# A four-layer graph network in one launch: the LSTM state's two parts added on GpSimd, edge sums and a wait moved

## The diff under test

There are three edits. GpSimd writes `hl_sum` = `hl_hi` + `hl_lo` tile by tile, as soon as the group's last LSTM item is done, and the second normalization adds that one tensor to X in place of the two parts. `hl_sum` takes the same memory as `hl_hi`. The sums over the edges' weights (four pairs of matmuls and, on VectorE, two products and two reductions) go from just before the first normalization into the fourth tile of the first layer's second matmul stage. TensorE starts the first LSTM item after 15 of the 16 tiles of the convolution, and waits for the sixteenth before the last gate of the second item.

```diff
+        hl_sum, = stage(("hl_sum", [P, TOK], F32))
...
             # GpSimd
+            for c in range(T):
+                pool.wait_ge(s["h_done"], NTH[4, 3, c // 4, 0] + 1)
+                lo, hi = hl_lo[:, cols(c, W)].bitcast(F32), hl_hi[:, cols(c, W)].bitcast(F32)
+                pool.tensor_tensor(hl_sum[:, cols(c, W)], hi, lo, ALU.add).then_inc(s["hl_sum"], 1)
...
             # VectorE, stats2
                 dve.bn_stats(st2[:, cols(t, 6)], O[:, cols(t, W)]).then_inc(s["stat2"], 1)
-            over(dve, T, 0, stats2)
+                if isinstance(t, int) and t == 3:
+                    dve.wait_ge(s["setup_pe"], 3)
+                    for e in range(EB):
+                        link(dve.tensor_tensor(ttr[:, :], bank[7][:, e * N:(e + 1) * N], dstc[:, e, :], ALU.mult))
+                        link(dve.tensor_reduce(lacol[:, e:e + 1], ttr[:, :], AX_X, ALU.add), "adje")
+            over(dve, T, 0, stats2, 4)
...
             # VectorE, before norm("1")
-            dve.wait_ge(s["setup_pe"], 3)
-            for e in range(EB):
-                link(dve.tensor_tensor(ttr[:, :], bank[7][:, e * N:(e + 1) * N], dstc[:, e, :], ALU.mult))
-                link(dve.tensor_reduce(lacol[:, e:e + 1], ttr[:, :], AX_X, ALU.add), "adje")
...
             # VectorE, add2
-                dve.tensor_tensor(v, x, pairs(hl_lo, t, u % (GRP // PAIR)).bitcast(F32), ALU.add).then_inc(s["tmp_ready"], 1)
-                dve.wait_ge(s["tmp_ready"], t + (T + 1))
-                return dve.tensor_tensor(v, v, pairs(hl_hi, t, u % (GRP // PAIR)).bitcast(F32), ALU.add)
+                r = u % (GRP // PAIR)
+                dve.wait_ge(s["hl_sum"], t + (2 - r))
+                return dve.tensor_tensor(v, x, pairs(hl_sum, t, r), ALU.add)
...
             # TensorE, layer2; the same lines go from before norm("1")
+                if isinstance(t, int) and t == 3:
+                    pe.wait_ge(s["dch"], at["srct"])
+                    for e in range(EB):
+                        for m in range(NB):
+                            ins = mm(bank[7][:, e * N:(e + 1) * N], srct[:, m, e * P:(e + 1) * P], adjs[:, m, :],
+                                     m == 0, m == NB - 1)
+                    ins.then_inc(s["setup_pe"], 1)
+            over(pe, T, 0, layer2, 4)
...
             # TensorE, lstm
+                    if k == 1 and gate == 3:
+                        pe.wait_ge(s["z1_copied"], T)
+                        pe.wait_ge(s["z1_low"], T)
...
-            pe.wait_ge(s["z1_copied"], T)
-            pe.wait_ge(s["z1_low"], T)
+            pe.wait_ge(s["z1_copied"], T - 1)
+            pe.wait_ge(s["z1_low"], T - 1)
```

More of the change, by code:

```diff
@@ L189, in build_program @@
                   "z1_copied", "z1_low", "gates_ready", "gates_read", "prod", "c_done", "tc_ready", "h_new",
-                  "h_high", "h_done"]
+                  "h_high", "h_done", "hl_sum"]
         names += ["xs_a", "q_pe", "k_pe", "v_pe", "q_hi", "k_hi", "q_lo", "k_lo", "v_c", "stk00", "stk01", "stk10", "stk11", "s_done",
@@ L1162, in layer2 @@
                     ins.then_inc(s["w2_done"], 1)
-            over(pe, T, 0, layer2)
+                if isinstance(t, int) and t == 3:
[6 more added lines that the diff above has]
+            over(pe, T, 0, layer2, 4)
             def norm(r):
@@ L1179, in norm @@
                 over(pe, T, 1, body, 8, unroll=4)
[L1180 to L1185, removed]
             pe.wait_ge(s["o_stored"], T)
```

## What the kernel has to compute

```python
x = layernorm(x + L0(x, adj))   # A_hat @ x, two linear layers, each with a batchnorm over all tokens
x = layernorm(x + L1(x, adj))   # two graph convolutions, then windowed LSTMs (below)
x = layernorm(x + L2(x))        # attention with 4 heads, masked by adj
x = layernorm(x + L3(x, adj))   # attention over 256 edges; scores get log(adj[src, dst] + 1e-8)

def L1(...):
    h = relu(adj @ (x @ Wg0 + bg0)); h = relu(adj @ (h @ Wg1 + bg1))
    for p in 1, 2, 3, 4:        # an LSTM of p steps over each window of p nodes,
        last = lstm(h in windows of p nodes)   # gates: W_ih @ x_t + W_hh @ h + bias
        h[last node of each window] = last
    return h
```

## Baseline

| what | before |
|---|---|
| time of three runs, median (lowest to highest) | 926.97 us (923.82 to 927.01) |
| the profiled execution: its time / its span in the trace | 926.02 us / 924.2 us |
| mean granted TensorE clock | 0.969 |
| busy: TensorE / VectorE / ScalarE / GpSimd | 831.4 / 673.1 / 636.0 / 150.1 us |
| chain that ended last: TensorE / VectorE / ScalarE / issue | 59% / 17% / 12% / 9% |
| first layer's second matmul stage (around the edge sums) | about 74 to 108 us |
| VectorE's four edge-sum operations (L645, L646) | 110.20 to 112.03 us, 0.42 us each |
| LSTM, first matmul to last write of `hl_lo` | 240.75 to 492.7 us |
| second normalization, first add on | 495.15 us |

### Profiler output for the unedited kernel

How to read it: one execution, slowest core, us unless ns; L and a number is a source line. 1 busy time by engine, 2 the same in 40 slices (tenths; PEclk the granted TensorE clock), 3 DMA queues, 4 the chain that set the end, 5 groups by cost and what they waited for, 6 DMA issues and landing times.

```text
span 924.2 us, 17241 instructions
## 1 busy us (share of the span) xinstructions
PE 831.4 (90%) x4880; PEld 638.0 (69%) x4880; DVE 673.1 (73%) x1679; ACT 636.0 (69%) x1454; POOL 150.1 (16%) x226
## 2 busy tenths in 40 slices
PE   5998798988899899999995768999999988997996
PEld 4663336988678789997782226666766653997995
DVE  5338886767698878877668957888888866456674
ACT  2556595555897776876554648999999979442576
POOL 1000001110000201000000024555444410112110
PEclk9998999999999999999997989999999999998898
DMA  4251001000000000000000026665555500000023
GB/s 103 77 188 71 0 0 46 1 0 1 24 1 1 23 1 1 1 1 0 1 1 0 0 65 142 138 137 121 121 120 121 130 2 0 1 0 1 24 69 91
DMA packets 37793, 42.20 MB, mean 46 GB/s; under 512 B 5360, under 2 KB 23920, under 8 KB 37232
## 3 DMA queue, kind: packets, MB, share of 16 engines
q1 hardware_dynamic: 36320, 41.17, 17.8%
q10 hardware_dynamic: 1296, 0.42, 0.3%
q0 software_dynamic: 128, 0.00, 0.0%
HBM read 12.21 MB, written 4.19 MB: 18 GB/s over the span
## 4 chain that ended last, share of the span: by engine, by line
PE 59%; DVE 17%; ACT 12%; issue 9%; SPq 1%; DVEq 1%; DMA 1%; ACTq 1%
PE bank L1114 56%; ACT ring L1022 4%; PE bank L1336 2%; DVE ring L672 2%; ACT hl_hi L959 2%; DVE pts L765 1%; DVE ring L731 1%; ACT y_hi L979 1%; DVE hl_lo L717 1%; DVE ring L707 1%; DVE ring L747 1%; DVE X L634 1%; SPq L388 1%; DVE hl_hi L715 1%; ACT ring L940 1%
## 5 line engine op out<-in xcount | busy, mean ns | idle before, releaser
L1002 ACT ACTIVATE ring<-bank,bl 128x512 f32<-128x512 f32 (+1 forms) x252 | 154.3, 650 | 58.6 <-PE bank L1114 57.9
L1022 ACT ACTIVATE ring<-ring,den 128x256 f32<-128x256 f32 x256 | 127.4, 501 | 15.8 <-DVE den L747 15.6
L747 DVE CUSTOM_DVE_ANT_0 ring<-bank,mbias 128x256 f32<-128x256 f32 x256 | 96.3, 418 | 28.1 <-PE bank L1114 28.1
L1114 PE MATMUL bank<-hl_hi,w_hi 128*128 128x512 f32 (+1 forms) x252 | 93.7, 372 | 5.1 <-DVE hl_lo L717 2.8
L1114 PE MATMUL bank<-hl_lo,w_hi 128*128 128x512 f32 (+1 forms) x252 | 93.4, 371 | 0.0
L1114 PE MATMUL bank<-hl_hi,w_lo 128*128 128x512 f32 (+1 forms) x252 | 93.2, 370 | 0.0
L438 POOL COPY ring<-X 128x512 f32 (+1 forms) x48 | 31.6, 659 | 322.8 <-PE bank L1114 197.7
L1336 PE MATMUL bank<-ident,ring 128*128 128x128 f32 x512 | 78.2, 276 | 4.6 <-DVE pts L765 1.7
L482 POOL CAST stk<-spl 32x1024 fp32r<-32x1024 f32 x64 | 66.1, 1033 | 92.1 <-DVE spl L783 82.6
L1114 PE MATMUL bank<-stk 128*128 128x256 f32 x256 | 71.9, 364 | 8.0 <-DVE den L747 6.3
L1114 PE MATMUL bank<-ring,cent 128*128 128x512 f32 x96 | 55.0, 660 | 19.4 <-DVE ring L733 9.1
(11 more groups left out here) (213 smaller groups left out, 2151.1 us busy)
## 6 DMA issues: line engine op xcount, KB each, us to landing
stk<-spl SPq DMA_DIRECT2D x192, 128.0 KB, 2.4
ring<-in_x_tok SPq DMA_DIRECT2D x32, 128.0 KB, 2.2
X<-in_x_feat SPq DMA_DIRECT2D x4, 1024.0 KB, 8.9
out_x<-ring SPq DMA_DIRECT2D x32, 128.0 KB, 1.8
ring<-in_wih_t SPq DMA_DIRECT2D x4, 256.0 KB, 2.7
ring<-in_whh_t SPq DMA_DIRECT2D x4, 256.0 KB, 3.0
adjs<-in_adj SPq DMA_DIRECT2D x1, 256.0 KB, 3.0
adjt<-in_adj_t SPq DMA_DIRECT2D x1, 256.0 KB, 3.6
```

Source lines behind the costliest of these rows:

```text
L747: ins = dve.tensor_tensor_reduce(pr(j0)[:, h * N:(h + 1) * N], bank[3 + j0 % 2][:, h * N:(h + 1) * N], mbias[:, r, h, :], -1.0, -NEG, ALU. ...
L1002: act.activation(ring[:, 2 * gate + u, 0:width], bank[2 * gate + u][:, 0:width], ACT.Tanh if gate == 2 else ACT.Sigmoid, bias=bl[:, p - 1, ...
L1022: ins = act.activation(pr(j0)[:, h * N:(h + 1) * N], pr(j0)[:, h * N:(h + 1) * N], ACT.Exp, scale=-1.0, bias=den[:, j0, h:h + 1], accum_ou ...
L1114: return pe.matmul(o, l, r, start=first, stop=last)
```

## Expected

The prediction saw its largest term in the second normalization, paced by VectorE (busy 42.80 of 47 us). Its terms summed as 927 - 13 + 2 - 0.8 = 915 us, with a range of 910 to 920.

## Measured

The kernel now needs 0.7% less time.

The changed kernel took 920.62 us (median of seven runs, 917.32 to 921.46), the kernel before on the same chips 926.5 us. The ratio is 0.993, with a 95% interval of 0.9909 to 0.9951: 5.9 us faster, half of what was forecast.

A forecast was written before the change was run, and what follows sets the result against it.

The forecast's parts named there:

- the stage behind the LSTM: Second normalization: without one of VectorE's two strided adds ScalarE sets the pace, 47 to about 34 us, -13 us.
- what GpSimd's adds cost: LSTM's tail, where VectorE is on the path: GpSimd's 16 adds and VectorE hinder each other, charged +2 us.
- The strongest way to the other side: GpSimd's adds stop VectorE entirely, 16 x 1.48 = 24 us against 14 won, giving 937 us; no separate chance stated.
- the edge sums: Before the first normalization: 1.8 us leave VectorE's path, 1.89 us of matmuls enter a nearly full TensorE stage; about 0.
- the early start of the LSTM: LSTM's first matmul had waited 2.29 us; ScalarE's table load keeps most of that, so -0.8 us.

## Review

### Why the prediction was right about the stage and wrong about the price of the adds

The forecast was 915 us, 12 us under 927; measured were 5.9 us, 920.62 against 926.5. The cause is GpSimd's 16 adds, which cost about 9 us where the forecast charged 2.

- **Right: the stage behind the LSTM.** The forecast was that without its second strided add VectorE no longer sets the pace of the second normalization, and that the stage falls by 13 us. It fell from 48.3 us to 34.4, by 13.9. That ScalarE would set the pace instead is not shown: the chain that ended last runs through TensorE for 26.94 us of the stage, and in its middle, from 509 to 530 us, TensorE, VectorE and ScalarE are busy for 21.0, 20.3 and 20.6 of 21 us. TensorE's 34.67 us of the 47 before already stood above ScalarE's 29.38. The size came out because it was taken from the third normalization, which has one add per tile and lasts 32 us, whichever engine paces it.
- **Wrong, and the main cause of the outcome: what GpSimd's adds cost.** The forecast charged 2 us, because one add of VectorE had taken 1.38 us instead of 1.07 beside a GpSimd copy of 1.47 us. The adds cost 9.2 us by the trace: with them left out, and only the state's large part added in the normalization, the kernel took 910.17 us, the tail (from the first group's last write of `hl_lo` to the first add of the normalization) was 15.84 us instead of 24.66, and the stage 34.02 instead of 34.38. With the adds made at the same moments but used by nobody, and both parts added by VectorE again, the tail was 24.66 us once more, and the kernel took 935.36 us. So it is no wait for sums. While GpSimd adds, a VectorE operation between SBUF tensors waits for the add in front of it, and the two take turns: 1.75 us instead of 0.69. Eleven such operations lie in the tail, one behind the other on the path to the normalization, and lose 10.8 us, of which only 1.9 us fall into a gap.
- **The step that failed** is the reading of the price. In the one overlap that the forecast took as a sample, VectorE's add lost 0.31 us. The charge of 2 us rests on this alone, as if every overlap cost about 0.3 us. It does not: the copy ended 0.45 us after the add had started, so the add could hardly have lost more. The copy itself lost more than the add: it took 1.47 us, and twelve others of its line 0.61 on average. Where GpSimd has adds in a queue, a VectorE operation meets a fresh one and loses about 1.06 us; the term put at 2 us measured 9.2. The Trainium skill (the page "SBUF — State Buffer", section "Who interferes with whom") describes the port pair that VectorE and GpSimd share as an exclusive lock: whoever comes first has it for the whole instruction, and a VectorE instruction with two SBUF inputs, or a cast in a mode that takes both ports, can be locked out while a GpSimd instruction reads SBUF. The trace agrees: the cast took 1.48 us instead of 0.42, and the product with an operand in PSUM kept its 0.67 to 0.69 us.
- **The strongest way to the other side** was that the adds stop VectorE for as long as they run, 24 us. They ran for 25.1 us and cost 9.2, since VectorE gets its turn between two adds, and since the last ones, behind the tail, fall into a gap: in the normalization the first four adds of VectorE took 6.53 us instead of 4.03, but the wait for ScalarE behind them was 1.25 us instead of 3.43, and the stage lost 0.36.
- **Right: the edge sums bring nothing.** 1.8 us left VectorE's path, 1.89 us of matmuls entered a stage paced by TensorE; the first normalization begins 0.33 us later.
- **Nearly right: the early start of the LSTM**, forecast at 0.8 us, is worth 1.4: TensorE's wait of 2.29 us is gone, and ScalarE's table load keeps the rest. With the 0.33 us of the edge sums the two edits bring 1.05 us, so part of the good agreement is that two small errors cancel.

Starting the adds only after the tail gave 917.45 us, with a stage of 39.2 us: the loss moved into the normalization and fell, by the trace, from 9.2 to 7.3 us. Making 12 of the 16 adds during the LSTM's four-step windows gave 913.2 us, though VectorE's products there took 1.46 us instead of 0.69. Eight of these 12 fell where VectorE had idle time and cost nothing; the first four fell where it had none, TensorE then waited 1.34 us for VectorE, and they cost 1.9 us. What counts is whether VectorE is on the path when GpSimd runs.

### What to carry to other kernels

In this kernel, work moved from VectorE to GpSimd was not off VectorE's path where both read SBUF at the same time: count the VectorE operations between SBUF tensors that the GpSimd work overlaps, and charge each with a whole wait (here 1.06 us beside an add of 512 elements per partition), not with the part seen in one chance overlap. Then look at where those operations lie: the same 16 adds cost 9.2 us in a tail that VectorE sets and 4.5 us when 12 of them ran earlier, most of these where VectorE had gaps. A stage that gets faster is only half of the answer; the stretch ahead of it, from the moment at which the helper may start, has to be summed as well.

### What the runs showed of the hardware that was not expected

- In these traces GpSimd and VectorE take turns one for one where both work between SBUF tensors: four adds and four VectorE operations shared 6.65 us, 1.67 us for each pair. With the adds held back until after the tail both kept a common period of 2.1 us per tile.
- The loss did not depend on who used the result: tails with used and with unused sums agreed at 24.66 us.
- A VectorE operation with one operand in PSUM ran at full speed beside GpSimd's adds (0.67 to 0.69 us), so part of each GpSimd add was free in the normalization when the adds ran there.
- GpSimd's strided adds, over 128 groups of four elements where 12 of them ran during the LSTM, were no slower than the contiguous ones: with VectorE idle one took 1.27 us, and two contiguous ones took 2.54 us together.
